# Local attention heads: turned scores with the maximum as a contraction row, and a value product with the probabilities stationary

### What is the reference?

```python
q = _split_heads(hidden_states @ Wq + bq)      # n, h, t, d with h = 16, d = 16
k = _split_heads(hidden_states @ Wk + bk)
v = _split_heads(hidden_states @ Wv + bv)
ctx = _local_attention(q, k, v)                # softmax(q k / sqrt(d)) v in windows of 256 keys
idx = _global_index(q)                         # bos, the 62 largest query norms, eos
qg = jnp.take_along_axis(q, idx[..., None], axis=-2)
g_scores = jnp.einsum('nhqd,nhkd->nhqk', qg, k) / math.sqrt(d)
g_probs = jax.nn.softmax(g_scores, axis=-1)
g_ctx = jnp.einsum('nhqk,nhkd->nhqd', g_probs, v)
ctx = ctx.at[bn, bh, idx].set(g_ctx)
```

### What was edited?

The heads stage is written anew, as straight code without a loop. The first scores are made one head at a time in two PSUM tiles of one bank, only for their maxima. After 16 heads the maxima are turned by two transposes, negated by ScalarE and stored by a DMA as row 50 of the query stacks; the key stacks have ones there. Eleven steps after the first scores, a second product of the same stacks, with keys stationary and 51 rows, gives scores that are already transposed and have the maximum subtracted. One exponential of 128 x 1024 makes the transposed probabilities of a pair. They are the stationary operand of the value product; the moving one is 16 value columns and a column of ones, whose result is the row sum. Stacks are held in a ring of three sequences. Removed lines of the engines' programs, which are printed above, are left out here.

```diff
         def _(pool):
             pool.wait_ge(small, 64)
             pool.tensor_copy(flags[:, :], a["kflag"][:, :]).then_inc(flags_ready, 1)
-            pool.memset(a["alone"][:, :, :, :], 0.0)
+            pool.memset(a["v"][:, :, :, HD:HD + 1], 1.0)
+            pool.memset(a["v"][:, :, :, HD + 1:2 * HD], 0.0)
...
                     dve.wait_ge(v_done, 2 * c + k + 1)
                     for u in range(2):
                         t = 4 * c + 2 * k + u
-                        ins = dve.tensor_tensor(a["v"][:, t * D:(t + 1) * D], v_ps[k][:, u * D:(u + 1) * D], bv[:, :], ALU.add)
+                        ins = dve.tensor_tensor(a["v"][:, t, :, 0:HD], v_ps[k][:, u * D:(u + 1) * D].rearrange("p (h d) -> p h d", d=HD),
+                                                bv[:, :].rearrange("p (h d) -> p h d", d=HD), ALU.add)
                     ins.then_inc(v_out, 1)
                     if 2 * c + k >= 1:
                         search(2 * c + k - 1)
...
-    LS, LEXP, LT, LV, LCOPY, LTURN, LOUT = 0, 1, 2, 3, 4, 5, 6
-    LBRANCH, LNORM, LSUM = 6, 7, 8
-    LOADS = 7
+    JOBS = HEADS1 + 1
+    RING = 3
+    LOADS = 14
+    LST, LPV, LOUT, LNORM, LSUM = 11, 12, 13, 14, 15
...
-        (qs, ks), alone = a["stacks"], a["alone"]
-        probs = sb("wprobs", [P, 2, 4 * T])
-        top = sb("wtop", [P, 2, 4])
-        neg = sb("wneg", [P, 2, 4])
-        pt = sb("wpt", [P, 2, 2, 2 * T])
-        total = sb("wtotal", [P, 2, 2, HALF])
-        inv = sb("winv", [P, 2, 2, HALF])
-        context = sb("wcontext", [P, 2, T])
-        s_ps = [ctx.enter_context(nc.psum_tensor(f"ws_ps{k}", [P, 4, T], F32)) for k in range(2)]
-        t_ps = [ctx.enter_context(nc.psum_tensor(f"wt_ps{k}", [P, 2 * T], F32)) for k in range(2)]
+        qs = [a["stacks"][0]] + [sb(f"q_stack{r}", [STACK + 1, HEADS1, T], F32R) for r in range(1, RING)]
+        ks = [a["stacks"][1]] + [sb(f"k_stack{r}", [STACK + 1, HEADS1, T], F32R) for r in range(1, RING)]
+        v, flags = a["v"], a["flags"]
+        top = sb("wtop", [P, 2, 2, P])
+        lowest = sb("wlowest", [HEADS1, 2, T], F32R)
+        probs = sb("wprobs", [P, 4, 2, 2, T])
+        inv = sb("winv", [P, 2, 2, 4])
+        s_ps = [ctx.enter_context(nc.psum_tensor(f"ws_ps{k}", [P, 2, T], F32)) for k in range(2)]
+        st_ps = [ctx.enter_context(nc.psum_tensor(f"wst_ps{k}", [P, 2, 2, T], F32)) for k in range(2)]
         o_ps = [ctx.enter_context(nc.psum_tensor(f"wo_ps{k}", [P, 2, T], F32)) for k in range(2)]
...
         @block.sync
         def _(sp):
-            with sp.Fori(1, NSEQ) as n:
+            for r in range(1, RING):
+                sp.dma_start(ks[r][3 * HD:STACK + 1, :, :].bitcast(F32),
+                             flags[:, :].bitcast(F32).rearrange("k (o t) -> k o t", o=1).to_broadcast([3, HEADS1, T])
+                             ).then_inc(flags_in, 16)
+
+            def load(n):
+                r = n % RING
+                if n >= RING:
+                    sp.wait_ge(st_done, (n - RING + 1) * PAIRS)
                 for half in range(2):
...
+                    for of, stack in ((0, qs[r]), (1, ks[r])):
+                        load_stacks(sp, m, stack, of, half, n, stack_in[r])
+                    load_open(sp, m, qs[r], half, n, stack_in[r])
+
+            load(1)
+            load(2)
+            for n in range(NSEQ):
+                sp.wait_ge(lowest_ready, n + 1)
+                sp.dma_start(qs[n % RING][STACK:STACK + 1, :, :].bitcast(F32), lowest[:, n % 2, :].bitcast(F32)
+                             ).then_inc(lowest_in[n % 2], 16)
+                if RING <= n + 2 < NSEQ:
+                    load(n + 2)
 
...
+            pool.memset(top[:, :, :, HEADS1:P], 0.0).then_inc(top_cleared, 1)
...
         @block.tensor
         def _(pe):
...
+            def scores(n, h):
+                r, job = n % RING, n * JOBS + h
+                if h == 0 and n >= 1:
+                    pe.wait_ge(stack_in[r], 16 * LOADS * ((n + RING - 1) // RING if r else n // RING))
+                if h == 1:
+                    wait(pe, lowest_ready, n)
+                else:
+                    wait(pe, top_ready, n * HEADS1 + (h - 1 if h else 0))
+                for t in range(2):
+                    mm = pe.matmul(s_ps[job % 2][:, t, :], qs[r][0:STACK, h, t * P:(t + 1) * P], ks[r][0:STACK, h, :],
+                                   start=True, stop=True)
+                mm.then_inc(s_done, 1)
+
+            def turn_top(n):
+                job = n * JOBS + HEADS1
+                if n == 0:
+                    pe.wait_ge(top_cleared, 1)
+                pe.wait_ge(top_ready, (n + 1) * HEADS1)
+                for t in range(2):
+                    mm = pe.transpose(s_ps[job % 2][:, 0, t * P:(t + 1) * P], top[:, n % 2, t, :], m.ident[:, :])
+                mm.then_inc(top_turned, 1)
+
+            def turned_scores(n, j, u):
+                g, r, h = n * PAIRS + j, n % RING, 2 * j + u
+                if h == 0:
+                    pe.wait_ge(lowest_in[n % 2], 16 * (n // 2 + 1))
+                    if n == 0:
+                        pe.wait_ge(flags_in, 32)
+                if u == 0:
                     wait(pe, exp_ready, g - 1)
...
+                for k in range(2):
+                    mm = pe.matmul(st_ps[g % 2][:, u, k, :], ks[r][0:STACK + 1, h, k * P:(k + 1) * P], qs[r][0:STACK + 1, h, :],
+                                   start=True, stop=True)
+                if u == 1:
+                    mm.then_inc(st_done, 1)
+
+            for s in ALL:
+                p, q = at(s, 0), at(s, LST)
+                if (n := last(s, 1)) is not None:
+                    turn_top(n)
+                for u in range(2):
+                    if p:
+                        scores(p[0], 2 * p[1] + u)
+                    if q:
+                        turned_scores(*q, u)
+                if (i := group(s, LPV)) is not None:
+                    n, quarter = divmod(i, 4)
+                    pe.wait_ge(exp_ready, 2 * i + 2)
+                    wait(pe, o_out, i - 1)
+                    for c in range(4):
+                        h = 4 * quarter + c
                         for t in range(2):
                             for k in range(2):
...
+                                mm = pe.matmul(o_ps[i % 2][:, t, 32 * c:32 * c + HD + 1],
+                                               probs[:, (2 * i + c // 2) % 4, c % 2, k, t * P:(t + 1) * P],
+                                               v[:, 2 * n + k, h, 0:HD + 1], start=k == 0, stop=k == 1)
+                    mm.then_inc(pv_done, 1)
 
         @block.scalar
         def _(act):
...
+            for s in ALL:
+                if (n := last(s, 1)) is not None:
+                    act.wait_ge(top_turned, n + 1)
+                    if n >= 2:
+                        act.wait_ge(lowest_in[n % 2], 16 * (n // 2))
+                    act.activation(lowest[:, n % 2, :], s_ps[(n * JOBS + HEADS1) % 2][0:HEADS1, 0, :], ACT.Copy, scale=-1.0
+                                   ).then_inc(lowest_ready, 1)
+                if q := at(s, LST):
+                    g = q[0] * PAIRS + q[1]
+                    act.wait_ge(st_done, g + 1)
+                    wait(act, pv_done, g // 2 - 1)
+                    act.activation(probs[:, g % 4].rearrange("p u k t -> p (u k t)"), st_ps[g % 2].rearrange("p u k t -> p (u k t)"),
+                                   ACT.Exp, scale=SCALE).then_inc(exp_ready, 1)
+                if (n := last(s, LNORM)) is not None:
+                    x.norm(act, n, 0)
 
         @block.vector
         def _(dve):
...
+            for s in ALL:
+                if p := at(s, 0):
+                    n = p[0]
+                    for u in range(2):
+                        h = 2 * p[1] + u
+                        dve.wait_ge(s_done, n * HEADS1 + h + 1)
+                        if h == 0:
+                            wait(dve, top_turned, n - 1)
+                        dve.tensor_reduce(top[:, n % 2, :, h], s_ps[(n * JOBS + h) % 2][:, :, :], AX.X, ALU.max).then_inc(top_ready, 1)
+                if (i := group(s, LOUT)) is not None:
+                    n, quarter = divmod(i, 4)
+                    dve.wait_ge(pv_done, i + 1)
+                    back = o_ps[i % 2][:, :, 0:P].rearrange("p t (h d) -> p t h d", d=2 * HD)
+                    dve.reciprocal(inv[:, i % 2, :, :], back[:, :, :, HD]).then_inc(inv_ready, 1)
+                    dve.wait_ge(inv_ready, i + 1)
+                    dve.tensor_tensor(m.branch[:, n * 2 * D:(n + 1) * 2 * D].rearrange("p (t h d) -> p t h d", t=2, d=HD)[:, :, 4 * quarter:4 * quarter + 4],
+                                      back[:, :, :, 0:HD],
+                                      inv[:, i % 2, :, :].rearrange("p t (h o) -> p t h o", o=1).to_broadcast([P, 2, 4, HD]),
                                       ALU.mult).then_inc(o_out, 1)
...
+                if (n := last(s, LOUT)) is not None:
+                    x.moments_branch(dve, n, 0, o_out, 4 * (n + 1))
```

(148 more changed lines are left out.)

### What did one profiled run look like?

The page is one execution under the profiler, slowest core; times in us unless marked ns, Lnnn a source line. Parts: engine busy times, 40 slices in busy tenths (PEclk is TensorE's granted clock), DMA queues, the critical chain, the costliest instruction groups (busy, mean ns, idle before and its releaser), DMA issues. The chain is left out here.

```text
span 1368.9 us, 26212 instructions
## 1 busy us (share of the span) xinstructions
PE 1214.9 (89%) x7632; PEld 1074.4 (78%) x7632; DVE 1023.8 (75%) x2384; ACT 844.2 (62%) x2229; POOL 426.9 (31%) x451
## 2 busy tenths in 40 slices
PE   3489999999999658999999999997768999997795
PEld 2389999999999547888888888886657888886684
DVE  4799999999999776667766776775555767775465
ACT  5367777777777564665665665665516777775543
POOL 4577777777777540000100100100200111111023
PEclk9689999999999858999999999999887999999897
DMA  5000000000000234000000000000383353530201
GB/s 207 1 1 1 0 0 0 0 0 0 0 0 0 60 115 139 0 0 2 0 0 0 0 0 0 0 0 0 125 207 48 48 70 47 67 50 0 74 16 46
DMA packets 27406, 45.40 MB, mean 33 GB/s; under 512 B 3172, under 2 KB 20870, under 8 KB 26886
## 3 DMA queue, kind: packets, MB, share of 16 engines
q1 hardware_dynamic: 27366, 44.93, 14.1%
HBM read 34.13 MB, written 10.75 MB: 33 GB/s over the span
## 5 line engine op out<-in xcount | busy, mean ns | idle before, releaser
L289 POOL TENSOR_TENSOR r_rstd<-r_ve,minus_half 128x2 f32<-128x2 f32 x24 | 17.4, 726 | 574.7 <-DVE r_ve L277 574.7
L394 PE MATMUL h_ps<-xt,up_w 128*128 (+1 forms) x384 | 166.7, 434 | 2.2 <-DVE up_w L1068 2.2
L732 POOL TENSOR_TENSOR probs<-probs,inv 128x256 f32<-128x256 f32 (+1 forms) x128 | 125.9, 1002 | 100.3 <-DVE inv L760 100.3
L395 PE MATMUL h_ps<-xt,up_w 128*128 (+1 forms) x384 | 150.7, 392 | 0.0
L396 PE MATMUL h_ps<-xt,up_w 128*128 (+1 forms) x384 | 150.6, 392 | 0.0
L811 DVE TENSOR_TENSOR qpart<-qb,trig 64x512 f32<-64x512 f32 x128 | 136.1, 1063 | 7.7 <-ACT qb L678 4.9
L1568 ACT ACTIVATE wprobs<-ws_ps,wneg 128x256 f32<-128x256 f32 x256 | 117.7, 474 | 23.9 <-DVE wneg L1597 23.3
L1594 DVE TENSOR_REDUCE wtop<-ws_ps 128x4 f32<-128x1024 f32 x64 | 78.3, 1224 | 62.0 <-PE ws_ps L1517 60.3
L1542 PE MATMUL wo_ps<-wpt,values_alone 128*128 128x256 f32 x512 | 121.6, 381 | 0.0
L716 ACT ACTIVATE probs<-probs,neg 128x128 f32<-128x128 f32 (+1 forms) x256 | 114.0, 461 | 2.3 <-DVE neg L781 2.3
L394 PE MATMUL eo_ps<-down_w,h_parts 128*128 128x256 f32 x384 | 108.5, 282 | 1.1 <-DVE h_parts L1085 1.1
(11 more groups left out here) (210 smaller groups left out, 3925.6 us busy)
## 6 DMA issues: line engine op xcount, KB each, us to landing
experts_raw<-in_experts SPq DMA_DIRECT2D x12, 768.0 KB, 4.2
qk_scratch<-wqk SPq DMA_DIRECT2D x16, 512.0 KB, 4.1
q_stack<-qk_scratch SPq DMA_DIRECT2D x48, 128.0 KB
k_stack<-qk_scratch SPq DMA_DIRECT2D x48, 128.0 KB
codes<-in_codes SPq DMA_DIRECT2D x1, 2304.0 KB, 8.8
x_res<-in_x SPq DMA_DIRECT2D x4, 512.0 KB, 5.7
wd_raw<-in_wd SPq DMA_DIRECT2D x1, 2048.0 KB, 10.4
wp_raw<-in_wp SPq DMA_DIRECT2D x1, 2048.0 KB, 14.7
```

Source lines behind the costliest of these rows:

```text
L394: pe.matmul(out, sh, mh, start=start and k == 0, stop=False, skip_group_check=True)
L395: pe.matmul(out, sh, ml, start=False, stop=False, skip_group_check=True)
L732: ins = pool.tensor_tensor(probs[:, j % 4, :, cols], probs[:, j % 4, :, cols], inv[:, j % 4, t:4:2].rearrange("p (u o) -> p u o", o=1).to_ ...
```

### How fast was the old version?

| | |
|---|---|
| time, median of 3 runs | 1370.45 us (1370.32 to 1372.32) |
| profiled execution, its span | 1368.9 us |
| TensorE matmul busy | 1214.9 us, 89% |
| VectorE busy | 1023.8 us, 75% |
| ScalarE busy | 844.2 us, 62% |
| GpSimd busy | 426.9 us, 31% |
| heads stage | about 1027 to 1249 us of the span |

### What was expected?

TensorE needs 2.54 us a pair, 2.9 with VectorE's wait; 17 + 10 + 154 + 24 + 4 make 209 us instead of 222, so 1357. Between that and 1316 with faster loads it took 1345 us, range 1312 to 1405.

### Did it help?

The edit cost 10.4% of the run time.

The changed kernel takes 1513.25 us (median of 4 runs, 1512.37 to 1513.58) against 1370.38 for the kernel before on the same chip: ratio 1.1038, 95% interval 1.1024 to 1.1051. It is slower by 143 us.

The account below looks back on a forecast made before the run.

Parts of the forecast that it names:

- strongest way to the other side: Heads stage: 17-column passes with waits keep TensorE at its entry clock of 1.2 GHz, kernel about 1410 us; slower 0.34.
- The waits for VectorE: Heads stage: waits between 17-column passes that might help keep TensorE at 1.2 GHz.
- a pair 4 us or more: Heads stage at 1.2 GHz: scores take twice as long, giving this time per pair of heads, kernel about 1410 us.
- first scores alone, with waits for loads: Stage start: eleven pairs of first scores paced by VectorE, 17 us, plus some 10 us of waiting.
- 53 pairs with both: Middle of the heads stage: 53 pairs at 2.9 us each, 154 us.
- tail and last steps: End of the heads stage: a tail without first scores, 24 us, and the last steps, 4 us.
- the stage before: Heads stage of the unchanged kernel: 64 pairs at 3.42 us, 219 us, about 222 with first and last steps.
- the pace of the transposes: Value products: sixteen passes follow at 0.102 us, as read from eight transposes, costing 1.64 us a pair.
- the case of loads that follow at 0.065 us: Heads stage: if weight loads can follow this closely, the stage is 168 us and the kernel 1316.
- The row of maxima: Early heads stage: its first row queues behind two loads of stacks, some 10 us of waiting.
- a reduce of 512 columns: VectorE's score maxima: the 1024-column reduce of 1.22 us, cut in two, estimated at 1.4 us a pair.
- the exponential of 1024 columns: ScalarE, heads stage: one exponential takes less than four times 0.474 us and stays hidden.

### Why was the prediction wrong?

**The main cause: TensorE's clock.** The forecast was 1345 us. Its sum took every matmul and weight load at the pace read while TensorE ran at 2.4 GHz, and that step failed: TensorE ran the whole heads stage at 1.2 GHz, granted clock 0.50, and the kernel took 1513.3 us instead of 1370.4. With value products that move 128 columns instead of 17, and nothing else of weight changed, the clock went to 1.00 during the first product and the kernel took 1379.9 us. So 133 of the 143 us lost are the clock. The forecast named the low clock as its strongest way to the other side, with 0.34 for slower and 1410 us. It had the mechanism there, but gave it too little weight and much too low a price. The waits for VectorE, which it made part of that mechanism, were not there: over the 275.9 us in which both kinds of scores and the products ran, TensorE stood still for 0.04 us.

**Why the clock was low.** The columns that the value products move decide it, all else being equal: with 17 and with 64 the granted clock stayed at 0.50, with 128 it went to 1.00. The change took out what had filled the array. Before, a pair of heads had eight transposes (128 rows, 128 columns) and eight passes of the value product (128 rows, 256 columns) beside four scores of 50 rows. After, it has eight scores, of 50 and 51 rows, and sixteen passes of 128 rows with only 17 columns. What share the narrow scores have in it was not measured. The profile calls TensorE busy in 275.86 of 275.9 us, and its weight loads in 267.32 of them, so the busy share does not show this. The Trainium skill, page TensorE: Matmul & The Clock Gate, section Part 1: The HAM clock gate, says that the throttled state is the default and that activity releases it, and speaks of how busy the engine has been. The two levels agree with every window here; "busy" does not agree if it is read as the profile's busy time: in a run with extra matmuls of 50 rows and 512 columns back to back, TensorE was busy 5.00 us of 5.00 in window after window at 0.50.

**It was not the entry.** The kernel before also entered the stage at 0.50, and rose 12 us later; the forecast feared that passes of 17 columns would keep the new stage at the clock of its entry. With extra float32 matmuls of 128 rows ahead of the products, the clock was at 1.00 when the first product began. It fell within that product, 5 to 6 us after the last of the extra matmuls, and the kernel took 1522.4 us. What the stage does, not how it is entered, keeps the clock down.

**The price of the low clock was mis-sized.** The forecast had "a pair 4 us or more": it doubled the scores and let the loads keep their pace. The time from one load to the next doubled as well. Passes with 17 columns followed at 0.214 us at the low clock and at 0.111 us at the full one, in the run just named before its clock fell, and in the kernel before with most of its value products cut to 17 columns. Thirty-two of them are 6.9 us instead of 3.8, and a pair took 5.2 us in the mean. The Trainium skill, page TensorE: Matmul & The Clock Gate, section LDWEIGHTS, gives the time of a load as its columns over 1.2 GHz, which makes an estimate of 107 ns for 128 columns: that is near the pace at full clock and half of what was measured at the low one; the measurement decides.

**The sum was short with the clock up, too.** The run with 128 columns has the loads, waits and order of the change, so it shows what the forecast's terms come to once the clock has risen. Its three parts, by windows (length, busy time and instructions of PE, PEld, DVE, ACT, POOL, then granted clock, DMA share, GB/s), with its two waits for DMA (us in total, times, longest) and one of its last value products:

```profile
1028.40:1063.90 35.50, 16.38 (x48) 11.62 (x48) 14.89 (x23) 1.66 (x2) 0.47 (x1) 0.50 0.81 94
1063.90:1234.20 170.30, 168.92 (x1268) 155.19 (x1268) 90.09 (x228) 63.03 (x71) 18.32 (x30) 0.97 0.41 49
1234.20:1268.00 33.80, 29.49 (x237) 27.45 (x236) 5.29 (x24) 12.18 (x14) 3.04 (x5) 1.00 0.01 2
```

```profile
PE ws_ps L1525 <- DMA q_stack<-open_scratch: 9.4, 1, 9.4
PE wst_ps L1547 <- DMA q_stack<-wlowest: 6.6, 1, 6.6
```

```profile
1258.55 3.84 PE L1569 MATMUL wo_ps<-wv,wprobs 128*128 128x128 f32 x32 [0.64 <-ACT wprobs L1587]
```

| part of the heads stage | forecast, us | measured with 128 columns, us | granted clock |
|---|---|---|---|
| first scores alone, with waits for loads | 17 + 10 | 35.5 | 0.50 |
| 53 pairs with both | 154 (2.9 each) | 170.3 (3.21 each) | 0.97 |
| tail and last steps | 24 + 4 | 33.8 | 1.00 |
| sum | 209 | 239.6 | |
| the stage before | 222 | 229.8 | 0.97 |

With the clock up from the first product on, the change still gains nothing: the kernel took 9.4 us more than the one before, ratio 1.007 (1.0053 to 1.0087). A full clock from the entry on was not measured with these products; by estimate it would be worth some 7 us more (eleven pairs of first scores at VectorE's 1.38 us instead of 1.57, and the first two pairs with both at 6.31 instead of 10.8 us, 1063.94 to 1074.78), which does not make it a gain.

The value products were the term most short. A pass was taken at 0.102 us, the pace of the transposes, and measured 0.112; thirty-two of them held TensorE for 3.77 us, from 1121.99 to the next score at 1125.76, where the forecast has 3.28. The scores between, with VectorE's pace, were right: forecast 2.50 us for two pairs, measured 2.54. The forecast then went from its sum of 1357 to 1345 us, for the case of loads that follow at 0.065 us; no trace shows that pace. The stage is entered with two waits for DMA, 9.4 us for the stacks of the second sequence and 6.6 us for the row of maxima behind them, where the forecast had 10 in all for the second and none for the first. In the tail TensorE waited 0.64 us in each two pairs for an exponential that nothing covered.

The stage before was 8 us longer than the forecast took it. Its 64 pairs at 3.42 us are 219 us and it allowed 3 more, but the scores of the last pair only start at 1246.48 us, and the transposes, value products and turns behind them take until 1258.24:

```profile
1246.48 0.74 PE L1517 MATMUL ws_ps<-k_stack,q_stack 50*128 50x256 f32 x4
...
1257.80 0.44 PE L1550 MATMUL wo_ps<-ident,wcontext 128*128 128x128 f32 x2 [0.46 <-ACT wcontext L1576]
```

**What held.** VectorE and ScalarE were off the path in the changed kernel: a reduce of 512 columns took 0.69 us (1.38 a pair, forecast 1.4), the exponential of 1024 columns 1.02 us (forecast under 1.9). The row of maxima did queue behind the loads of two sequences: its first store took 14.0 us from issue to landing. The weight load and not the moving columns paced a pass of 17: passes with 17 and 128 columns followed equally fast at full clock, and 64 columns instead of 17 left the kernel's time as it was at the low one.

Not tried: stacks padded to 128 rows, and an order of loads that takes the two waits away.

### What carries over to other kernels?

Turning a matmul so that the small operand moves saved moving columns here, 17 for 256, and no weight loads: sixteen a pair instead of eight. Once the load is the pace, the saved columns are worth nothing, while TensorE may be left with so little work in its array that it runs at 1.2 GHz. Before trusting such a change, list for the stage the rows and columns that each matmul uses, and read the granted clock beside the busy share, not the busy share alone. Where loads set the pace, more moving columns can cost nothing and give the clock back: 128 instead of 17 made this kernel 133 us faster.

### What did the runs show of the hardware?

- The rows of the array in use made a difference to the clock. Float32 matmuls of 512 columns took it from 0.50 to 1.00 with 128 rows and left it at 0.50 with 50 rows, same type, columns and count.
- So did the moving columns. Value products of 128 rows between scores of 50 and 51 rows took the clock from 0.50 to 1.00 with 128 columns, and left it at 0.50 with 17 and with 64.
- The spacing of weight loads of 128 x 128 float32 went with the clock: 0.111 us at 1.00, 0.214 us at 0.50.
- At 0.50, passes with 17 and with 64 moving columns gave the same time for the kernel within 2.3 us (1513.3 and 1515.6 us), and at 1.00 passes with 17 and 128 columns followed at 0.111 and 0.112 us.
- Where little filled the array, short waits came with some falls of the clock: with the value products of the kernel before cut to 17 columns in seven heads of eight, it fell from 1.00 to 0.50 for 3 to 4 us after three of six waits of 0.98 or 0.99 us, and not after the others. The uncut kernel kept 1.00 from 1041 us to the end of the stage.
